# One transformer block on one core: the output weights scaled and split earlier, the next x loaded ahead of the transposes, the last pair's operands in another place

### What is the reference?

```python
x = x + LN(attention(LN(x)))      # 16 heads of 64, rotary q and k, causal, output weight Wo (1024 x 1024)
x = x + LN(ffn(LN(x)))            # ffn(u) = u @ weight.T + bias + (u @ A.T) @ B.T   (weight 1024 x 1024)
def LN(x): return (x - mean(x)) / sqrt(var(x) + 1e-5)
```

### What does the change do?

The diff touches four things.

1. **Scales.** The probes of W_O and W_F and their sums of squares move to the first batch, one quarter per slot; W_O's scale is taken in slots 5 and 6 of that batch, W_F's in slots 0 to 2 of the last one.
2. **Splits.** W_O is loaded and split in four units (half of the rows by half of the columns): two in slots 1 and 2 of the last batch (in W_V columns that are through), two in slot 6. LoRA's maxima stay in slot 1, the late scales move to slot 2, LoRA's split to slot 3. Of the seven W_F blocks four are built in slots 4 and 5 (`wf_early`: one difference and four low parts on VectorE, four high parts on ScalarE, per half), in the columns of W_Q and W_K that are through; the other three (`wf_late`) at the end of slot 7 and in step 0, with their differences on GpSimd. `o_buf`, the attention output read back from DRAM, goes to the other columns of regions 1 and 0.
3. **x ahead of the transposes.** In steps 2 to 15 SP stores tile 0 and loads x of tile 0 before the three transposes; store and load of tile 1 stay behind them. VectorE's last addition for tile 0 (`finish`) moves ahead of the work it followed, and LoRA's scaling moves from behind both tiles into the residual of tile 1.
4. **Last pair.** Its splits are made at the end of step 15, and its three transposes write `xt_last` in region 2, W_O's place; they wait for the last attention output instead of the block products.

```diff
 def slot(b, kind, p):                                  # SP
+    if first:
+        if p == 0:
+            sp.wait_ge(w_low_done, CHUNKS * (W_K + 1))
+        sp.wait_ge(squares_done, CHUNKS * W_O + p)
+        load_probe(p)
     if last_b and p == 0:
-        for c in (0, 1):
-            load_raw(W_O, c, probe=True)
-    if last_b and 1 <= p <= 4:
+        load_wo(0)
+        load_wo(1)
+    if last_b and p in (3, 4):
         for m in range(2):
-            w, c = (W_O, m) if p == 4 else late_chunk(p, m)
-            sp.wait_ge(squares_done, CHUNKS * W_O + 2 * p - 1 + m)
-            load_raw(w, c, probe=p < 4)
+            if p == 3:
+                sp.wait_ge(w_low_done, CHUNKS * W_O + 1 + m)
+            elif m == 0:
+                sp.wait_ge(wf_low, 4)
+            load_wf(p - 3 + 2 * m, wf_raw["early"][m], wf_in["early"][p - 3 + 2 * m], True)
     if last_b and p == 6:
-        sp.wait_ge(w_low_done, CHUNKS * W_O + 2)
-        load_raw(W_O, 3)
-        ...
-        load_o(0, 0)
+        sp.wait_ge(wf_low, 8)
+        load_wo(2)
+        load_wo(3)
     ...                                                # the transposes of P, the store of the output
-    if last_b and p == 5:
-        sp.wait_ge(w_low_done, CHUNKS * W_O + 1)
-        load_raw(W_O, 2)
     if last_b and p == 6:
+        ...
+        load_o(0, 0)
         sp.wait_ge(v_done, 8 * B)
-        load_raw(W_F, 1)
-        load_raw(W_F, 3)
-    if last_b and p == 7:
-        ...
-            load_raw(W_F, 2 * n)
+        for m in range(2):
+            load_wf(1 + 2 * m, wf_raw["late1"][m], wf_in["late"][1 + 2 * m], True)
+        sp.wait_ge(qk_done[0], PAIRS * B)
+        for m in range(2):
+            load_wf(2 * m, wf_raw["late0"][m], wf_in["late"][2 * m], False)
...
+def x_transposes(j, kind):
+    into = xt_last if kind == TP else xt
+    if kind == TP:
+        sp.wait_ge(ao_done, TILES)
+    else:
+        need(sp, ff_done, j - 1)
+    ...
+    sp.dma_start_transpose(into[0][:, :, :], xh).then_inc(xt_h_in, 16)
+    ...                                                # the other two, as before
+def turn_over(j, kind, t):
+    sp.wait_ge(y_done, 2 * j - 3 + t)
+    sp.dma_start(out_tiles[2 * j - 4 + t], y_out[:, t]).then_inc(y_stored[t], 16)
+    if kind < TP:
+        at = (2 * kind + t) % 4
+        sp.dma_start(x2[at], x_tiles[2 * j + t]).then_inc(x_tile_in[at], 16)
 def step(j, kind, bq, loads):                          # SP
+    if 2 <= kind < TP:
+        turn_over(j, kind, 0)
     if 1 <= kind <= TP:
-        ...                                            # the three transposes
+        x_transposes(j, kind)
     ...
+    if kind >= TP:
+        turn_over(j, kind, 0)
     if kind >= 2:
-        for t in range(2):
-            ...                                        # store and load of tile t
+        turn_over(j, kind, 1)
 def step(j, kind, bq, loads):                          # PE
     if kind == 1:
-        pe.wait_ge(wf_low, 14)
+        pe.wait_ge(wf_low, 8)
     ...                                                # LoRA, M5, M1, third block product
+    if kind == 1:
+        pe.wait_ge(wf_low, 14)
     block_product(at, S2, T2, BANK_U, False).then_inc(m6_done, 1)
 def slot(b, kind, p):                                  # VectorE
-    if last_b and p >= 6:
-        split_low(W_O, {6: 1, 7: 3}[p])
+    if last_b and p == 6:
+        wo_low(2)                                      # ahead of inverse(g)
     ...
+    if first and p == 5:
+        join_max(W_O)
+    if first and p == 6:
+        weight_scale(W_O)
+        ...
     if last_b and p == 1:
         lora_max()
+        wo_low(0)
     if last_b and p == 2:
-        join_max(W_O)
-    if last_b and p == 3:
-        weight_scale(W_O)
-        ...
-    if last_b and p == 4:
-        late_scales()
-    if last_b and p in (5, 6):
-        split_low(W_O, {5: 0, 6: 2}[p])
+        wo_low(1)
+        late_scales()
+    if last_b and p == 3:
+        lora_split()
+    if last_b and p in (4, 5):
+        wf_early(p - 4)
+    if last_b and p == 6:
+        wo_low(3)
     ...                                                # o_evac, low parts of Q and K
     if last_b and p == PAIRS - 1:
-        wf_prepare(0, 1)
+        wf_late(0, 1)
 def residual(j, kind, bq, a):                          # VectorE
     ...                                                # statistics of the attention output
+    if with_lora:                                      # a == 1
+        lora_second(j)
     v.tensor_tensor(x_t, x_t, u1[min(kind, 1)][a], ALU.add).then_inc(x2_done, 1)
     ...                                                # statistics of the sum
+    if with_lora:
+        lora_stack(j)
     v.tensor_scalar(xn2[a], x_t, ...)
 def step(j, kind, bq, loads):                          # VectorE
+    finish(j, kind, 0)                                 # the last addition for tile 0
     s_low_first / scale_and_shift / s_low_rest
+    finish(j, kind, 1)
     for a in range(2):
         residual(j, kind, bq, a)
     ...
+    if kind == TP - 1:                                 # after c22, ahead of c11
+        s_low_first(j)
+        s_low_rest(j)
 def slot(b, kind, p):                                  # ScalarE
+    if last_b and p == 6:
+        wo_high(2)                                     # ahead of the exponentials
     ...
+    if last_b and p in (1, 2):
+        wo_high(p - 1)
+    if last_b and p in (4, 5):
+        wf_early(p - 4)
     ...
+    if first:
+        late_squares(p)
+    if last_b and p == 6:
+        wo_high(3)
+    if last_b and p == PAIRS - 1:
+        wf_late(0, 1)
+wf_late(0, 1)                                          # GpSimd, after its last slot: three
+wf_late(1, 0)                                          # differences or sums each, 128 x 1024
```

More of the change, by code:

```diff
@@ L204, in sandwich_kernel @@
         tables_in = sem("tables_in")
-        raw_in = [[sem(f"raw_in_{w}_{c}") for c in range(CHUNKS)] for w in range(5)]
+        raw_in = [[sem(f"raw_in_{w}_{c}") for c in range(CHUNKS)] for w in range(3)]
         x_in = [sem(f"x_in{t}") for t in range(ST)]
         lora_in = sem("lora_in")
+        probe_in = sem("probe_in")
+        wo_in = [sem(f"wo_in{u}") for u in range(4)]
+        wf_in = {"early": [sem(f"wf_in{c}") for c in range(CHUNKS)],
+                 "late": [sem(f"wf_again_in{c}") for c in range(CHUNKS)]}
         o_stored = [sem(f"o_stored{a}") for a in range(2)]
@@ L353, in raw_of, with wo_unit, quarter, wf_part @@
         def raw_of(w, c):
[L355 to L363, removed]
+            return w_raw[w][:, KC * c:KC * (c + 1), :]
+        def wo_unit(u):
+            return slice(4 * (u % 2), 4 * (u % 2) + 4), slice(HALF * (u // 2), HALF * (u // 2) + HALF)
+        def quarter(rows, c):
+            return rows[:, 4 * c:4 * c + 4, :].rearrange("p (k s) n -> p k s n", k=2)
+        def wf_part(wb, q, hl):
+            return wf[wb][:, 2 * q:2 * q + 2, hl, :].rearrange("p k (s n) -> p k s n", s=2)
         block = ctx.enter_context(nc.Block())
@@ L652, in ao_product, with block_product @@
                 last.then_inc(ao_done, 1)
-            def block_product(xb, wb, bank, start, ks=range(4)):
+            def block_product(xt, xb, wb, bank, start, ks=range(4)):
                 for k in ks:
@@ L992, in slot, with wf_late @@
+            def wf_late(n, q):
+                lo, hi = wf_raw[f"late{q}"]
+                wf_low_part(9 + 3 * n, T3, q, quarter(lo, 1))
+                wf_low_part(10 + 3 * n, T2, q, quarter(lo, 0))
+                wf_low_part(11 + 3 * n, T4, q, quarter(hi, 0))
             def slot(b, kind, p):
@@ new lines, in wf_high_part, with wf_early @@
+            def wf_high_part(wb, q, src):
+                s.activation(wf_part(wb, q, 0), src, ACT.Copy, scale=pow2[:, W_F:W_F + 1]).then_inc(wf_high, 1)
+            def wf_early(q):
+                lo, hi = wf_raw["early"]
+                act.wait_ge(scale_done, W_F + 1)
+                for which in range(2):
+                    act.wait_ge(qk_done[which], PAIRS * (B - 1) + 4)
+                act.wait_ge(wf_in["early"][q], 32)
+                wf_high_part(W11, q, quarter(lo, 0))
+                act.wait_ge(wf_in["early"][q + 2], 32)
+                wf_high_part(W22, q, quarter(hi, 1))
+                wf_high_part(W21, q, quarter(hi, 0))
+                act.wait_ge(wf_mix, q + 1)
+                wf_high_part(T1, q, quarter(lo, 1))
@@ new lines, in wf_late @@
+            def wf_late(n, q):
+                lo, hi = wf_raw[f"late{q}"]
+                act.wait_ge(w_low_done, CHUNKS * (W_O + 1))
+                act.wait_ge(wf_mix, 3 + 3 * n)
+                wf_high_part(T3, q, quarter(lo, 1))
+                act.wait_ge(wf_mix, 4 + 3 * n)
+                wf_high_part(T2, q, quarter(lo, 0))
+                act.wait_ge(wf_mix, 5 + 3 * n)
+                if n == 0:
+                    for hl in range(2):
+                        act.wait_ge(pt_in[hl], 16 * PAIRS * B)
```

(7 more changed lines are left out.)

337 lines of the change are left out of this document (180 added, 157 removed).

### What did one profiled run look like?

The page is one execution under the profiler, slowest core; times in us unless marked ns, Lnnn a source line. Parts: engine busy times, 40 slices in busy tenths (PEclk is TensorE's granted clock), DMA queues, the critical chain, the costliest instruction groups (busy, mean ns, idle before and its releaser), DMA issues.

```text
span 2141.3 us, 33950 instructions
## 1 busy us (share of the span) xinstructions
PE 1961.0 (92%) x12000; PEld 950.7 (44%) x12000; DVE 1524.9 (71%) x3497; ACT 924.3 (43%) x2091; POOL 491.6 (23%) x457
## 2 busy tenths in 40 slices
PE   4699999999999999999999995879999999998995
PEld 2244444444444444444444443434444444443442
DVE  5787787787787787787887878775665566566654
ACT  6555555554555555455555755322221121212111
POOL 0222232222222222222222222111122111111220
PEclk8899999999999999999999997989999999999998
DMA  7064464564475554664663766454343435443332
GB/s 301 17 127 99 103 130 85 113 139 89 96 137 91 106 122 89 116 122 80 129 128 77 201 167 169 121 145 119 110 114 75 113 79 140 98 132 74 74 74 74
DMA packets 540644, 244.97 MB, mean 114 GB/s; under 512 B 511441, under 2 KB 511569, under 8 KB 539442
## 3 DMA queue, kind: packets, MB, share of 16 engines
q1 hardware_dynamic: 540466, 242.68, 49.5%
HBM read 81.16 MB, written 33.55 MB: 54 GB/s over the span
## 4 chain that ended last, share of the span: by engine, by line
PE 59%; issue 15%; DVE 10%; POOL 5%; SPq 3%; ACT 3%; DMA 2%; POOLq 0%; DVEq 0%; ACTq 0%
PE ps L533 10%; PE ps L535 10%; PE ps L534 10%; PE ps L558 5%; PE ps L572 5%; PE ps L544 5%; PE ps L546 5%; PE ps L545 5%; PE ps L658 4%; POOL arena L1412 3%; SPq L478 1%; POOL sm L1409 1%; DVE stx L1063 1%; ACT v_split L1314 1%; SPq L484 1%
## 5 line engine op out<-in xcount | busy, mean ns | idle before, releaser
L533 PE MATMUL ps<-arena,region 128*128 128x512 f16 x1024 | 391.2, 382 | 10.9 <-DVE region L777 10.8
L534 PE MATMUL ps<-arena,region 128*128 128x512 f16 x1024 | 390.1, 381 | 0.0
L535 PE MATMUL ps<-arena,region 128*128 128x512 f16 x1024 | 390.1, 381 | 0.0
L1004 DVE CUSTOM_DVE_ANT_0 ps<-ps,con,pow 128x384 f32<-128x384 f32 (+3 forms) x512 | 247.0, 556 | 146.5 <-PE ps L558 146.3
L1372 POOL TENSOR_TENSOR turn<-turn,con 128x512 f32<-128x512 f32 x128 | 144.1, 1126 | 898.0 <-DVE turn L819 881.1
L658 PE MATMUL ps<-region,arena 128*128 128x512 f16 x1152 | 277.6, 399 | 42.4 <-ACT v_split L1347 42.4
L1272 ACT ACTIVATE ps<-ps,neg_max 128x384 f32<-128x384 f32 (+3 forms) x512 | 258.2, 510 | 91.9 <-DVE neg_max L1004 91.9
L1213 ACT ACTIVATE arena<-ps,row_inv 128x384 f16<-128x384 f32 (+3 forms) x512 | 221.2, 543 | 48.7 <-DVE row_inv L845 48.7
L832 DVE SCALAR_TENSOR_TENSOR arena<-ps,row_inv,arena 128x384 f16<-128x384 f32 (+3 forms) x512 | 239.6, 542 | 1.0 <-ACT arena L1213 1.0
L544 PE MATMUL ps<-region,arena 128*128 128x512 f16 x512 | 195.5, 382 | 16.3 <-DVE region L777 16.3
L658 PEld LDWEIGHTS ps<-region,arena 128*128 128x128 f16 x1152 | 115.6, 102 | 192.1 <-ACT v_split L1347 49.2
(11 more groups left out here) (154 smaller groups left out, 2794.4 us busy)
## 6 DMA issues: line engine op xcount, KB each, us to landing
arena<-x SPq DMA_DIRECT2D x40, 512.0 KB, 3.9
attn_scratch<-o_both SPq DMA_DIRECT2D x64, 256.0 KB, 2.4
out<-v_split SPq DMA_DIRECT2D x32, 512.0 KB, 4.1
arena<-wo SPq DMA_DIRECT2D x8, 1024.0 KB, 6.7
arena<-wf SPq DMA_DIRECT2D x8, 1024.0 KB, 7.5
region<-attn_scratch SPq DMA_DIRECT2D x4, 2048.0 KB, 8.2
turn<-x SPq DMA_DIRECT2D x16, 512.0 KB, 6.2
arena<-attn_scratch SPq DMA_DIRECT2D x4, 2048.0 KB, 8.1
```

The source lines that it names most:

```text
L533: mm(o, w[:, k, 0, cols], xnt[par][:, k, 0, :], start=(k == 0), stop=False)
L534: mm(o, w[:, k, 0, cols], xnt[par][:, k, 1, :], start=False, stop=False)
L535: last = mm(o, w[:, k, 1, cols], xnt[par][:, k, 0, :], start=False, stop=(k == KT - 1))
L1004: v.tensor_tensor_reduce(out=unit_ps(j, a), in0=unit_ps(j, a), in1=causal[:, 512 - width:512], scale=pow2[:, S_NEG:S_NEG + 1], scalar=HIGH ...
```

### How long did it take before?

| what | value |
|---|---|
| time, median of 3 runs | 2148.5 us (2148.03 to 2150.28) |
| the profiled execution's own time | 2143.08 us |
| its span | 2141.3 us |
| PE busy | 1961.0 us, 92%, 12000 matmuls |
| VectorE busy | 1524.9 us, 71% |
| ScalarE busy | 924.3 us, 43% |
| GpSimd busy | 491.6 us, 23% |
| mean granted clock of PE | 0.963 |

### What was predicted before the run?

Batches up to 1285 us were taken as TensorE-bound; the 14 steps lost 67 us to waits and slow clock. Terms -65 - 9.5 + 0.4 + 0.5 + 5 = -68.6 from 2148.5 gave 2080 us, range 2066 to 2096.

### Did it help?

The edit saved 3.3% of the run time.

The changed kernel takes 2076.2 us (median of 4 runs, 2075.5 to 2078.8) against 2148.3 (2139.7 to 2150.3) of the kernel before: ratio 0.9674, 95% interval 0.9646 to 0.9702. That is 72.1 us less; forecast were 2080 and 68.6. The profiled executions stand at 2075.5 and 2143.1 us. The changed kernel was run only these four times; the kernel before, run again beside the experiments, had medians of 2143.0, 2139.1 and 2142.8 us, against which the gain is 63 to 67. So differences of a few us between runs further down are read from stretches of the profiled executions, not from the medians.

The account below looks back on a forecast made before the run.

Parts of the forecast that it names:

- (a): Steps 2 to 15: x loaded ahead of the transposes ends the waits for M5's copy; gain 65 us.
- (b): Last pair: early splits and W_O's place leave 6.2 of PE's 15.7 us wait; gain 9.5, between 7 and 15.
- (c, d): End: a final add ahead of the last tile's scale, +0.4 us; first batch: loads, squares, one scale, +0.5.
- (e): Last batch: new scales and splits lengthen its slots; attention output starts at 1360 instead of 1339.9, 20 us later.
- (f): Front of step 1: 15 of the 20 us come back; with (e) together +5, between -10 and +20.
- rival 1: Steps 2 to 15: the transposes become the late ones, 11 to 57 us given back, say 2112 us; chance 15%.
- rival 2: Last batch: P's transposes behind weight loads hold slots 5 to 7, +20 us, 2101; chance 12%.
- rival 3: Steps 2 to 15: x early but M5's copy still late, +14 to +20 us, 2097; chance 6%.
- Rival 4: Steps 2 to 15: transposes start only when both copies have landed; slower, 2215 us within 15; chance 5%.

Follow-up runs that it names:

- the old batch: The kernel before with only the steps' new order and the last pair's new place, scales and splits of output weights unmoved: 2067.8 us.
- the run with the pieces: The old batch plus the change's part 1, late scales and LoRA's split cut into three pieces in slots 2 to 4: 2064.8 us.

### Why was the prediction right, point by point?

**The steps (a).** Shown. Undoing x's place brings the waits for M5's copy back, and the margins of one step are those worked out: x at +9.6 (forecast +12), the copy's end at +26.8 (+26.8), 0.9 to spare (0.9). The transposes paid what the rows of before said: the first one's issue takes 6.61 us against 4.19, 2.4 more, and they start 0.6 later, so about 3 of the 5.2 us of slack went (forecast 2.7 to 3.7). The estimate by the Trainium skill's ring order (DMA: Bandwidth & Descriptors, Queues, rings and completion order) was 2.4 for 1 MB, and the row agrees. Two sizes were off by little. The 2 us set aside for stray waits were not needed. And "nothing" for LoRA's place is true only behind x's (1.7 us): while x is late it is worth 11 to 17, so the terms of (a) don't add up one by one.

**The last pair (b).** Shown, in both halves, 9.8 for 9.5.

**The end and the first batch (c, d).** +1.0 and +0.8 for +0.4 and +0.5. The first is the earlier addition, as forecast: with the addition of tile 0 back behind, the end takes 10.1 us again, where every other run with the earlier addition has 11.0. The second lies within what executions differ by, and no experiment takes it apart.

**The last batch (e).** The sign, the places and the sizes hold: 165.6 us for 163.3, with slot 4 as the largest miss (25.9 for 24.0: by PE's timeline its Q and K products ran from 1271.99 to 1283.58, 11.6 us for 10.5, since their first five matmuls still ran at the lower clock behind the wait of 4.2 us ahead of the scores; that is 1.1 of the 1.9). The cause named for slot 5 was shown by taking it away. For slot 6 taking it away gave 3.0 us of the 4.7 expected.

**The front of step 1 (f).** The forecast was 1413 and 1436 for step 1's products and step 2; measured 1416.1 and 1440.1, so (e) and (f) together cost 8.2, not 5, inside the range of -10 to +20. Of the 4 us, 3 were there at the attention output's start. One step of the reasoning was wrong: tile 1's chain was to wait for the last P V, which ended at 1385.6. The timeline of GpSimd in the changed kernel shows another start of that chain:

```profile
1363.62 2.35 POOL L1543 TENSOR_TENSOR arena<-arena 128x1024 f32<-128x1024 f32 x1 [21.12 <-DMA arena<-wf]
...
1377.48 3.21 POOL L1547 TENSOR_TENSOR region<-region 128x1024 f32<-128x1024 f32 x1
1380.66 0.59 POOL L1533 TENSOR_TENSOR sm<-sm,con 128x1 f32<-128x1 f32 x1
```

The late quarters of W_F landed at 1363.5, and GpSimd's six differences and sums ran from there to 1380.7 ahead of tile 0's power; tile 0 was through at 1387.5 and only then tile 1 began, normalised at 1396.5 where 1393 was forecast. VectorE was no earlier: its last low part of that half, waiting for P's transposes, ended at 1378.5. Which of the two would bind without the other was not tried. Little hangs on it: in the changed kernel VectorE's layer norm of tile 0 waits for the last P V as well (`pv_done`), and it ran at 1386.7, 1.1 us behind the P V's end. So tile 1's chain could have begun about 1 us earlier at most, and most of the 3.5 us between 1393 and 1396.5 is the 2.9 by which the attention output had started late.

**The rivals.** The transposes late (rival 1) needs 2.3 us more of slip: moving the addition by some 4 us brought it about. The last batch dearer (rival 2) did not come: P's transposes behind a load cost 2.5 us in slot 5, not 20 in three slots. M5's copy still late (rival 3): the 0.9 us held in all steps. Rival 4, slower, would have shown the transposes waiting for the copies' landing, 12.6 us; the first one's issue grew by 2.4.

**The sum.** That it came out so close (68.6 us for 67.7 in the profile) is partly luck: the steps gave 2.7 us more than forecast and the last batch with step 1 took 3.2 more.

### What carries over to other kernels?

A transfer that someone waits for goes ahead of those with slack, and the price, read from rows, is the slip of what then stands behind it: here about 3 of 5.2 us, for 4 to 5 us in each of 14 steps. Work moved into a stretch costs there what exceeds the slack of the engine that does it, so test such a part by leaving it out: parts 1 and 2 of this change cost 7 to 9 us beside the two that gained 77. They were not separated as they stand; part 1 with its remaining work spread in pieces took 3.2 us less than the old batch. Effects of an order don't add: LoRA's place was worth 11 to 17 us with x late and 1.7 with x early.

### What did the runs show of the hardware?

GpSimd's multiplication of 128 x 512 took 1.09 us alone and 3.12 to 3.15 beside VectorE's low part of W_O, which has two inputs in SBUF and had started up to 0.18 us earlier; the kernel before shows the same in slot 5 of its last batch (3.13). In the run with the pieces it ended at 1298.26, 0.95 after the low part's end at 1297.31, as if it had done nothing until VectorE was through, and moving the low part away brought 1.09 back. This agrees with the Trainium skill (SBUF — State Buffer, SBUF: two separate sides): the pair of ports that the two engines share is "an **exclusive lock**, not a bandwidth split", held for a whole instruction by whichever began first.
